# Query constants ahead of the probabilities' split, transposes ahead of the router's products, the last normalisation behind the modulations

## The edit

Three things in the attention stage. VectorE computes the first three products of the query constants after the statistics of the next group and before the low half of the probabilities, the fourth before the low halves of u, and the closing small operation after the first of these; the products' unread output gets a place of its own. TensorE transposes the next group's rows before the router's products instead of after them. ScalarE modulates the next group before the last quarter of the second normalisation instead of after it.

```diff
-    logit_parts, = over(cursor[0], ("logit_parts", [P, ROWS], F32))
+    logit_parts, qc_junk = over(cursor[0], ("logit_parts", [P, ROWS], F32), ("qc_junk", [P, D], F32))
...
-    qc_junk = prob[:].rearrange("p s t -> p (s t)")
...
# TensorE
+            if cur and not g_tiles:
+                pe.wait_ge(pro_evac, PRO_END)
+            if nxt:
+                transpose_xn(i.plus(1), False)
             if prev2:
                 pe.wait_ge(h2t_done, 4 * p2.n + 4)
...
                     last = pe.matmul(lg_bank[k * QUAD:(k + 1) * QUAD, :], wg_s[:, k, :], h2t[:, k, :],
                                      start=True, stop=True)
                 last.then_inc(parts_full, 1)
-            if cur and not g_tiles:
-                pe.wait_ge(pro_evac, PRO_END)
-            if nxt:
-                transpose_xn(i.plus(1), False)
...
# ScalarE
             if cur:
                 empty_u(3)
+            if nxt:
+                modulate(i.plus(1))
             if prev:
                 normalise2(3)
-            if nxt:
-                modulate(i.plus(1))
...
# VectorE
+        def query_row(g, s):
+
+            wait_past(dve, qc_raw, 4 * g.n + s)
+            dve.scalar_tensor_tensor(out=qc_junk[:], in0=xa[g.par][:, s, :], scalar=1.0,
+                                     in1=vc_tab[:, bass.ds(batch_of(g), 1), :].rearrange("p b d -> p (b d)"),
+                                     op0=ALU.mult, op1=ALU.mult, accum_out=QRAW[:, s:s + 1]).then_inc(qc_raw, 1)
+
         def query_const(g):
 
-            b = batch_of(g)
-            for s in range(GS):
-                if s > 0:
-                    dve.wait_ge(qc_raw, 4 * g.n + s)
-                dve.scalar_tensor_tensor(out=qc_junk, in0=xa[g.par][:, s, :], scalar=1.0,
-                                         in1=vc_tab[:, bass.ds(b, 1), :].rearrange("p b d -> p (b d)"), op0=ALU.mult,
-                                         op1=ALU.mult, accum_out=QRAW[:, s:s + 1]).then_inc(qc_raw, 1)
             dve.wait_ge(qc_raw, 4 * g.n + 4)
...
             if nxt:
                 stats1(i.plus(1))
+            if cur:
+
+                for s in range(GS - 1):
+                    query_row(i, s)
             if prev:
                 dve.wait_ge(pt_hi_done, p1.n + 1)
...
             if cur:
+                query_row(i, GS - 1)
                 for s in range(GS):
-                    if s == 2:
-                        query_const(i)
                     dve.wait_ge(u_hi_done, 4 * n + s + 1)
                     dve.tensor_tensor(u_lo[:, s, :], big[s][:, :], u_hi[:, s, :].bitcast(F32), ALU.subtract) \
                         .then_inc(u_split, 1)
+                    if s == 0:
+                        query_const(i)
```

More of the change, by code:

```diff
@@ L1263, in _ @@
         dve.wait_ge(made, POOL_MADE)
-        def query_const(g):
-            b = batch_of(g)
-            for s in range(GS):
-                if s > 0:
-                    dve.wait_ge(qc_raw, 4 * g.n + s)
-                dve.scalar_tensor_tensor(out=qc_junk, in0=xa[g.par][:, s, :], scalar=1.0,
-                                         in1=vc_tab[:, bass.ds(b, 1), :].rearrange("p b d -> p (b d)"), op0=ALU.mult,
-                                         op1=ALU.mult, accum_out=QRAW[:, s:s + 1]).then_inc(qc_raw, 1)
+        def query_row(g, s):
[3 more added lines that the diff above has]
+                                     op0=ALU.mult, op1=ALU.mult, accum_out=QRAW[:, s:s + 1]).then_inc(qc_raw, 1)
+        def query_const(g):
             dve.wait_ge(qc_raw, 4 * g.n + 4)
-            dve.tensor_scalar(QCS2[g.par], QRAW, qc_bc[:, bass.ds(b, 1)], SCALE, ALU.add, ALU.mult) \
+            dve.tensor_scalar(QCS2[g.par], QRAW, qc_bc[:, bass.ds(batch_of(g), 1)], SCALE, ALU.add, ALU.mult) \
                 .then_inc(qc_ready, 1)
```

## What the kernel has to compute

```python
h = _layernorm(x, axis=-1) * (1 + ca) + sa
x = x + ga * _L0_attn_ref(h, Wq, bq, Wk, bk, Wv, bv, Wo, bo)
h = _layernorm(x, axis=-1) * (1 + cb) + sb
x = x + gb * _L0_ffn_ref(h, Wg, bg, W1, b1, W2, b2)
...
scores = jnp.einsum('bnse,bnte->bnst', Q, K) * SCALE
attn = jax.nn.softmax(scores, axis=-1)
local = jnp.einsum('bnst,bnte->bnse', attn, V)
...
score = jax.nn.softmax(xf @ Wg + bg, axis=-1)
gate = jnp.max(score, axis=-1)
idx = jnp.argmax(score, axis=-1)
```

## Where the time went without the edit

| | before |
|---|---|
| median of 3 runs | 1887.14 us (1886.38 to 1889.94) |
| the profiled execution | 1889.13 us, span 1887.4 us |
| TensorE matmul busy | 1796.1 us (95%) |
| VectorE busy | 1225.6 us (65%) |
| ScalarE busy | 822.7 us (44%) |
| GpSimd busy | 870.3 us (46%) |
| TensorE in 348 to 385 us, about one group | 35.86 of 37 us |
| VectorE in the same stretch | 32.41 of 37 us |
| ScalarE, GpSimd in the same stretch | 18.65, 21.66 of 37 us |

### Its profile

How to read it: one execution, slowest core, us unless ns; L and a number is a source line. 1 busy time by engine, 2 the same in 40 slices (tenths; PEclk the granted TensorE clock), 3 DMA queues, 4 the chain that set the end, 5 groups by cost and what they waited for, 6 DMA issues and landing times.

```text
span 1887.4 us, 28151 instructions
## 1 busy us (share of the span) xinstructions
PE 1796.1 (95%) x9137; PEld 1486.9 (79%) x9138; DVE 1225.6 (65%) x1882; ACT 822.7 (44%) x1322; POOL 870.3 (46%) x709
## 2 busy tenths in 40 slices
PE   8999999999999549999999999999998999999998
PEld 3677787787787437888888888888888988888886
DVE  4568888888887753556554554537658886455762
ACT  2544554544554322433433343335545564334541
POOL 2145655656665441334343432416636757233632
PEclk9999999999999879999999999999999999999999
DMA  8322432342242524343535434345545455434622
GB/s 276 140 92 90 138 131 90 119 149 89 103 166 89 178 68 160 130 142 125 190 134 180 146 123 144 116 157 190 175 142 205 164 210 182 155 123 156 215 88 67
DMA packets 137915, 270.77 MB, mean 143 GB/s; under 512 B 17633, under 2 KB 18221, under 8 KB 137862
## 3 DMA queue, kind: packets, MB, share of 16 engines
q1 hardware_dynamic: 115338, 221.27, 33.6%
q0 software_dynamic: 22528, 48.86, 8.1%
HBM read 237.71 MB, written 50.72 MB: 153 GB/s over the span
## 4 chain that ended last, share of the span: by engine, by line
PE 77%; DVE 14%; issue 4%; ACT 3%; DMA 1%; POOL 0%; DVEq 0%; POOLq 0%; ACTq 0%; SPq 0%
PE bank L328 23%; PE bank L330 23%; PE bank L329 23%; PE bank L773 3%; DVE prob L1271 2%; DVE h L1377 2%; DVE xr L1381 2%; DVE stats L1156 2%; PE bank L715 1%; DVE u_lo L1399 1%; PE bank L816 1%; PE bank L598 1%; PE bank L536 1%; PE bank L587 1%; DVE h_lo L1438 0%
## 5 line engine op out<-in xcount | busy, mean ns | idle before, releaser
L1438 DVE TENSOR_TENSOR h_lo<-h_f,h_hi 128x512 fp32r<-128x512 f32 x256 | 221.3, 885 | 363.4 <-ACT h_f L1090 363.2
L1089 ACT ACTIVATE h_hi<-bank,b_col 128x512 fp32r<-128x512 f32 x256 | 176.4, 689 | 599.6 <-PE bank L330 582.1
L328 PE MATMUL bank<-bt_hi,w_hi 128*128 128x512 f32 (+4 forms) x1024 | 360.3, 352 | 8.4 <-DVE w_lo L1409 5.6
L330 PE MATMUL bank<-bt_hi,w_lo 128*128 128x512 f32 (+4 forms) x1024 | 359.4, 351 | 0.0
L329 PE MATMUL bank<-bt_lo,w_hi 128*128 128x512 f32 (+4 forms) x1024 | 359.4, 351 | 0.0
L328 PE MATMUL bank<-w_hi,h_hi 128*128 128x512 f32 x832 | 326.9, 393 | 3.3 <-DVE h_lo L1438 2.5
L329 PE MATMUL bank<-w_lo,h_hi 128*128 128x512 f32 x832 | 325.4, 391 | 0.0
L330 PE MATMUL bank<-w_hi,h_lo 128*128 128x512 f32 x832 | 324.9, 391 | 0.0
L328 PEld LDWEIGHTS bank<-bt_hi,w_hi 128*128 128x128 f32 x1024 | 194.7, 190 | 33.6 <-issue 9.6
L329 PEld LDWEIGHTS bank<-bt_lo,w_hi 128*128 128x128 f32 x1024 | 194.7, 190 | 21.0
L330 PEld LDWEIGHTS bank<-bt_hi,w_lo 128*128 128x128 f32 x1024 | 194.7, 190 | 20.3
(11 more groups left out here) (265 smaller groups left out, 3220.4 us busy)
## 6 DMA issues: line engine op xcount, KB each, us to landing
raw<-in_L_ffn_W_dram SPq DMA_DIRECT2D x128, 1024.0 KB, 5.5
xa<-in_L_attn_x_dram SPq DMA_DIRECT2D x16, 1024.0 KB, 5.3
xr<-in_L_attn_x_dram SPq DMA_DIRECT2D x16, 1024.0 KB, 8.1
out_dram<-xr SPq DMA_DIRECT2D x16, 1024.0 KB, 10.2
h_rows<-h SPq DMA_DIRECT2D x16, 1024.0 KB, 4.3
b_bc<-in_L_ffn_b_dram SPq DMA_DIRECT2D x16, 256.0 KB, 6.2
wm_a<-in_L_wmod_dram SPq DMA_DIRECT2D x2, 1024.0 KB, 11.1
wm_b<-in_L_wmod_dram SPq DMA_DIRECT2D x2, 1024.0 KB, 11.2
```

Of the source, the lines that this page charges most:

```text
L328: pe.matmul(o, a_hi, b_hi, start=start, stop=False)
L330: return pe.matmul(o, a_lo, b_hi, start=False, stop=stop)
L1089: act.activation(h1_hi[b % 2][:, j, :], h_bank[j][:, :], ACT.Relu, bias=bias)
L1438: dve.tensor_tensor(h1_lo[b % 2][:, j, :], h1_f[:, j, :], h1_hi[b % 2][:, j, :].bitcast(F32), ALU.subtract) \
```

## Measured

Change in run time: -0.28%.

| | before | after |
|---|---|---|
| median | 1889.94 us (1886.38 to 1891.54, 9 runs) | 1885.0 us (1881.82 to 1885.66, 9 runs) |
| ratio, 95% interval | | 0.9972 (0.9962 to 0.9982) |
| span of the profiled run | 1887.4 us | 1883.7 us |
| first scores of the walk start | 90.39 us | 89.65 us |
| scores of the walk's third group start | 157.53 us | 156.54 us |

A forecast was written before the change was run, and what follows sets the result against it. TensorE was taken to bound the attention stage; removing its 0.69 us wait in fifteen groups gives 10.3 us, less one or two for new short waits: 1878 us, range 1873 to 1885 us.

The forecast's parts named there:

- The third u_lo is done before TensorE asks for it: Attention stage, transposition of the next group's rows: third u_lo done about 333 us instead of 336.4 us, before TensorE asks.
- the transposes run in one piece: TensorE, next group's rows: transposes come 1.0 us earlier, ahead of the router's products, without the wait in their middle.
- the router's products cover the last evacuation: TensorE behind the transposes: router's products cover the last evacuation; u_lo ends at 335.2 us, scores start at about 336.4 us.
- A group takes about 36.4 us: Attention stage, before the change: one group of 512 rows takes about 36.4 us, bounded by TensorE.
- The moved products fit into the idle time before pt_lo: VectorE: three products at about 0.73 us, 2.2 us together, fit into 2.40 us of idle time; pt_lo hardly moves.
- The strongest way to the other side: Moved products collide with GpSimd's normalisation, 1.67 us each; pt_lo 1.6 us too late, net loss 0.9 us a group, about 1901 us.
- The gain of 0.69 us a group: TensorE's wait for the third u_lo, 9.0 us over thirteen groups, goes: 0.69 us gained in each group.
- One or two us off for new short waits on modulated rows: One or two us taken off the whole gain, since the chain through the normalisation and ScalarE has little slack.
- ScalarE keeps pace because modulation starts earlier: Modulation starts about 1 us earlier, so ScalarE keeps pace with the first g tile, a few tenths to spare.
- Fifteen groups count: Attention stage: the gain of 0.69 us counts in fifteen groups, 10.3 us in all.
- The expert stage stays: Expert stage, behind the attention stage: stays as it is.

## Afterwards

### Why the prediction was right about the first wait and wrong about the next one

Main cause of the outcome: the change takes away a wait of TensorE for u_lo, the low half of the attention's value product (9.0 us listed in 150 to 605 us; afterwards none). TensorE then asks for its next value so much earlier that this one is late: ht_lo, the low halves of the next group's modulated rows, which VectorE writes while GpSimd scales and shifts other rows. Per group (mean of twelve) the attention stage took 36.01 us before, 35.69 us after, and 35.03 us in the changed kernel with GpSimd's scaling and shift cut to 16 of 512 columns, where ht_lo takes 693 ns instead of 1704 and TensorE has no wait. So 0.98 us a group were to be had, one third of it was got. At the end of the stage 2.8 of 6.3 us went again. With the same cut in the kernel before, a group took 34.97 us and TensorE had no wait listed either: both waits come from GpSimd working beside VectorE, and the change exchanges one for the other, smaller one.

The gain is uneven. In the first four of the twelve groups 0.74 us a group were got (36.03 to 35.29 us), in the last eight 0.12 us (36.00 to 35.88). In the changed kernel GpSimd starts on the second normalised rows 3.7 to 3.9 us ahead of the scores in the first four and 2.9 to 3.5 us ahead in the last eight, and all eight listed waits for ht_lo fall there. The eight are the ones that VectorE's program runs as a loop (`dve.Fori(3, NG // 2 - 1)`); in it the first residual comes 4.1 to 4.8 us behind pt_lo, the low half of the probabilities, and outside it 3.9 us. That the loop is the cause is not shown: no run takes it apart.

Why the new wait was hidden before. GpSimd has eight operations on the second normalised rows of a group. Before the change:

```profile
332.79 1.30 POOL L1611 TENSOR_TENSOR h<-h,cb_tab 128x512 f32<-128x512 f32 x1 [1.28 <-ACT h L1016]
337.38 3.74 PE L773 MATMUL bank<-ht,gt 128*128 128x128 f32 x32
339.82 3.08 DVE L1217 TENSOR_TENSOR ht_lo<-ht,ht_hi 128x512 fp32r<-128x512 f32 x2 [0.30 <-ACT ht L957]
```

The first g tile (the product of the modulated rows with m that follows the scores) needs the fourth ht_lo 5.76 us after the scores start, read where nothing holds it, in the kernel with GpSimd cut short:

```profile
328.29 3.84 PE L772 MATMUL bank<-ht,gt 128*128 128x128 f32 x32
...
334.05 0.39 PE L327 MATMUL bank<-ht_hi,m_hi 128*128 128x512 f32 x1
```

Before the change the wait for u_lo held the scores until 4.59 us after GpSimd's start, so the fourth ht_lo was needed at 10.35 us and there at 10.11 us. After it the scores of that group start at 3.46 us (333.86 us, GpSimd at 330.40), so it is needed at 9.22 us and there at 9.68 us (340.08 us). With ScalarE's part of the change undone the modulated rows came 0.7 us later after GpSimd's start, the last ht_lo ended 9.67 us after it as against 9.68 us, and the kernel took 1883.98 against 1885.0 us. This has a limit: with VectorE's part alone, in the first four groups, the first ht_lo came 4.3 us after GpSimd's start instead of 3.2, and the last one ended at 11.1 us.

Point by point, each step of the prediction in a few words, then what became of it:

- The third u_lo is done before TensorE asks for it, the transposes run in one piece, the router's products cover the last evacuation: right. TensorE waits for u_lo no more in the walk, and 16 transposes, 8 router's products and the scores follow without a gap.
- A group takes about 36.4 us: that is one of the longer distances (36.38 us); the mean of twelve is 36.01 us. The sum doesn't use it.
- The moved products fit into the idle time before pt_lo: right. They took 690 ns each, and pt_lo started within 0.1 us of the end of pt_hi, its input. They do meet GpSimd, which the prediction didn't reckon with: GpSimd's small operation beside them takes 1.39 to 1.54 us instead of 1.02, its scaling of the next rows starts later, and VectorE's residual with it. With the three products cut to 16 of 512 columns this is undone and a group takes 35.49 us, so it is worth up to 0.20 us a group.
- The strongest way to the other side, that the moved products would each take 1.67 us beside GpSimd's first normalisation and cost 0.9 us a group: did not happen. GpSimd's wide scaling began at 314.79 us, when the last of the three had ended at 314.52 us.
- The gain of 0.69 us a group, taken from the list of idle times: mis-sized. The list has twelve waits of 0.75 us on average, and each is longer than listed: one listed at 0.57 us was 0.74 us, since the second eight transposes start 1.66 us after the first eight, and eight in a row take 0.92 us (sixteen take 1.83 us in the changed kernel). That makes about 0.92 us a group; the whole loss against the kernel without GpSimd's work is 0.98 us.
- One or two us off for new short waits on modulated rows: this is the step that failed. The new wait is 0.66 us a group, 7.9 us over twelve groups, instead of one or two. The chain named for it, normalisation and ScalarE, was not the slow link either: that is VectorE's ht_lo, four operations of 0.69 us that take 6.73 us beside GpSimd; the normalisation only sets when GpSimd begins. It stood in the trace of before: ht_lo took 1254 ns on average, an operation that takes 693 ns with GpSimd cut short.
- ScalarE keeps pace because modulation starts earlier: it does, but with the other two parts in place its own new order has no effect on the time, see above.
- Fifteen groups count: the end of the stage was left out. In the last group the transposes behind the scores need GpSimd's last shift, which gained 4.9 us where the scores gained 6.3, and then the sixteen transposes took 3.44 instead of 1.97 us at a granted clock of 0.86 and 0.68 instead of 1.00. The share of the clock is read from the trace, no run isolates it.
- The expert stage stays: right, 1196.8 and 1196.6 us.

The two mis-sized terms, a wait worth more than 0.69 us and a new wait worth more than one or two us in all, err in opposite ways; that the time came out as near to the forecast as it did is in part luck.

Taken over the whole kernel, both large parts are needed. VectorE's part alone gave 1895.01 us, slower than before (ratio 1.0029): the transposes end late, modulation begins late, TensorE waits 10.9 us for ht_lo. It lost this in the first four groups (36.73 us each) and behind the last scores; in the last eight groups it took 35.89 us, as much as the whole change. The order of TensorE and ScalarE alone gave 1899.09 us (1.0051): the listed wait for u_lo doubles to 18.1 us.

### What to carry to other kernels

Before a wait is counted as a gain, look for the value that is needed next, and work out when it is ready and when it will be asked for once the wait is gone; here that margin was 0.24 us in the group shown (up to 0.49 us in others) against a gain of 1 us. An operation whose mean in the list stands far above its shortest row (1254 against 690 ns) is a link that depends on what runs beside it, and its end must be counted from the other engine's start. Sizes of TensorE's waits are better taken from the distance between equal points of two periods than from listed idle times. Look at the periods one by one before taking their mean: here eight of twelve groups gained 0.12 us each and four 0.74 us.

### What the runs showed of the hardware

- VectorE's operations with both inputs in SBUF and GpSimd's two-input operations held each other up: 0.69 us became up to 1.7 us for ht_lo, 1.27 us became 1.50 and 1.73 us for GpSimd's; one ht_lo and one operation of GpSimd together advanced about every 1.7 us. VectorE's u_lo, with one input in PSUM, took 678 ns before and 687 ns after, on average. The Trainium skill, "SBUF — State Buffer", section "Who interferes with whom", says that a VectorE instruction with two SBUF inputs contends with a GpSimd instruction that reads SBUF and that one with at most one SBUF input, outside certain modes, does not; these numbers agree.
- Tiny operations are delayed too, on both engines: VectorE's 128x4 TENSOR_SCALAR of the query constants took 1054 ns beside GpSimd's scaling and shift and 229 ns with these cut short, and GpSimd's 128x4 operation grew from 1.02 to 1.43 us beside VectorE's 128x512 products.
- Starting VectorE's series 0.7 us later did not end it later (9.67 against 9.68 us after GpSimd's start); starting it 1.1 us later, with VectorE's part alone, did (11.1 against 9.6 to 9.7 us, in the first four groups).
- After 3.84 us without work TensorE's granted clock read 0.86 and 0.68 in the next two stretches, means of its levels of 2.4 GHz (1.00) and 1.2 GHz (0.50), and sixteen transposes took 3.44 instead of 1.97 us; after 2.44 us, in the kernel before, it stayed at 1.00. The length of the idle time doesn't decide it alone: behind a wait of 2.13 us ahead of the last scores the clock stayed at 1.00 in the kernel before, and fell to 0.50 with TensorE's and ScalarE's parts alone, where the 32 products of the scores took 5.44 instead of 3.81 us.
